# Four-layer graph network: scales taken from weight bounds, operand pairs written straight from PSUM, and two adjacency blocks copied by ScalarE

**Profile.** One profiled execution on the slowest core, in us unless ns is written; L12 is line 12 of the kernel. 1 busy time (PEld: TensorE's weight loads), 2 busy tenths in 40 slices (PEclk: granted clock), 3 DMA queues, 4 the chain that ended last, 5 costly groups with the idle time before them and its releaser, 6 DMA issues.

```text
span 1326.8 us, 32535 instructions
## 1 busy us (share of the span) xinstructions
PE 976.1 (74%) x12016; PEld 739.2 (56%) x12016; DVE 997.8 (75%) x1271; ACT 572.3 (43%) x1383; POOL 629.0 (47%) x445
## 2 busy tenths in 40 slices
PE   4957447777699999999992458787871577666774
PEld 3645346777344444444441458777771577545674
DVE  7894878999455565555436689999998789848996
ACT  2322005666101101101111378787881588706984
POOL 1018888888888788888878889500000000000000
PEclk9978567555799999999995688888885689957998
DMA  7534113555122222222303277877745977505774
GB/s 164 122 95 94 22 26 110 178 181 181 29 73 72 79 78 67 78 79 65 77 2 106 62 250 263 296 262 273 267 154 198 355 271 292 224 0 207 304 287 154
DMA packets 73566, 202.20 MB, mean 152 GB/s; under 512 B 36667, under 2 KB 37467, under 8 KB 73509
## 3 DMA queue, kind: packets, MB, share of 16 engines
q1 hardware_dynamic: 57300, 186.25, 38.7%
q10 hardware_dynamic: 2465, 13.60, 4.4%
q0 software_dynamic: 13744, 1.59, 3.9%
HBM read 155.30 MB, written 45.63 MB: 151 GB/s over the span
## 4 chain that ended last, share of the span: by engine, by line
PE 36%; DVE 35%; issue 17%; DMA 6%; ACT 2%; DVEq 2%; another core or an unknown queue 1%; SPq 0%; ACTq 0%
PE ps L1516 23%; DVE arena L890 4%; DVE arena L856 4%; DVE arena L844 3%; DMA base_room<-ohd_table 3%; DVE arena L865 2%; PE ps L1383 2%; DMA hl_room<-in_edge_attr_dram 2%; DVE arena L933 2%; PE ps L1477 2%; PE ps L1340 2%; DVE arena L870 2%; DVE h_room L870 2%; DVE base_room L1048 1%; PE ps L1370 1%
## 5 line engine op out<-in xcount | busy, mean ns | idle before, releaser
L532 POOL DMA_INDIRECT w_table<-wpa,slot_i x425 | 623.7, 1468 | 218.0 <-issue 218.0
L1516 PE MATMUL ps<-arena,hl_room 125*128 125x500 f16 (+1 forms) x1750 | 344.2, 353 | 11.5 <-DVEq L1112 10.8
L1325 PE MATMUL ps<-arena 125*128 125x64 f16 (+1 forms) x3900 | 234.8, 212 | 79.5 <-ACT arena L572 50.9
L1516 PEld LDWEIGHTS ps<-arena,hl_room 125*128 125x128 f16 x1750 | 155.7, 97 | 172.6 <-DVEq L1111 11.0
L1325 PEld LDWEIGHTS ps<-arena 125*128 125x128 bf16 x3900 | 180.8, 103 | 84.7 <-ACT arena L572 49.9
L675 ACT ACTIVATE part_room<-ps 128x500 f16<-128x500 f32 (+1 forms) x70 | 38.0, 543 | 319.3 <-PE ps L1516 236.1
L1120 DVE SCALAR_TENSOR_TENSOR part_room<-ps,part_room 128x500 f16<-128x500 f32 (+1 forms) x70 | 43.5, 622 | 157.2 <-ACT part_room L675 136.9
L1330 PE MATMUL ps<-arena 125*128 (+1 forms) x1300 | 138.0, 206 | 0.0
L572 ACT ACTIVATE arena<-ps 128x384 f32<-128x384 f32 x325 | 131.0, 506 | 13.4 <-PE ps L1330 9.5
L598 ACT ACTIVATE arena<-ps,part_room 128x64 f32<-128x64 f32 x500 | 107.5, 339 | 25.1 <-PE ps L1325 17.0
L1330 PEld LDWEIGHTS ps<-arena 125*128 125x128 bf16 x1300 | 116.0, 109 | 0.6
(11 more groups left out here) (254 smaller groups left out, 1471.4 us busy)
## 6 DMA issues: line engine op xcount, KB each, us to landing
hl_room<-slot_rows SPq DMA_DIRECT2D x49, 832.0 KB, 4.3
arena<-slot_rows SPq DMA_DIRECT2D x38, 832.0 KB, 15.9
arena<-ohd_table SPq DMA_DIRECT2D x26, 832.0 KB, 4.9
arena<-ohs_table SPq DMA_DIRECT2D x25, 832.0 KB
base_room<-ohd_table SPq DMA_DIRECT2D x24, 832.0 KB, 5.8
hl_room<-in_edge_attr_dram ACTq DMA_DIRECT2D x17, 750.0 KB
ohs_table<-xs_room SPq DMA_DIRECT2D x25, 448.0 KB
ohs_table<-xs_room SPq DMA_DIRECT2D x25, 384.0 KB
```

Of the source, the lines that this page charges most:

```text
L532: pool.indirect_dma_start(w_table, bass.IndirectOffsetOnAxis(slot_i[:, u:u + 1], 0), wpa[:, u], None).then_inc(S[f"w_out{g % 2}"], 16)
L1325: last = pe.matmul(ps[:, m % RING, o:o + b - a], slots[:, k * L:(k + 1) * L], rhs, start=(i == 0), stop=(i == 1))
L1516: last = pe.matmul(ps[:, c, 0:w], hl[0:P, u, s, :], adj[:, s, c * CH * P:c * CH * P + w], start=(s == 0), stop=(s == T - 1))
```

**Starting point.**

| stretch (us from the span's start) | what | TensorE busy | DVE busy | ACT busy | granted clock |
|---|---|---|---|---|---|
| 215 to 332 | adjacency | 89.00 | 105.07 | 77.20 | 0.52 |
| 697 to 762 | end of L0, norm, inputs of L1 | 21.10 | 41.90 | 14.77 | 0.63 |
| 1008 to 1036 | end of L1, norm, inputs of L2 | 2.86 | 21.43 | 3.33 | 0.50 |
| 1156 to 1202 | end of L2, its two weight matrices, norm, inputs of L3 | 22.80 | 23.55 | 5.43 | 0.59 |

**Reference program.**

```python
h = relu(layernorm(x)); x += L0(h)      # 10 steps h = 0.9*norm*(A @ (norm*h)) + 0.1*h0
h = relu(layernorm(x)); x += L1(h)      # q,k,v = h@wq, h@wk, h@wv; exp(clip(q[s].k[d], -10, 10)) attention over edges
h = relu(layernorm(x)); x += L2(h)      # h @ W_self.T + b_self + (sum_e(h[s]*w_e)/deg) @ W_neigh.T + b_neigh
h = relu(layernorm(x)); x += L3(h)      # ci * sum_e sigmoid(edge_attr @ ps_w.T) * (cj*h)[s]
```

**Modification.**

- The last block of each adjacency tile goes to its place by ACT, the overflow block by ACT to a separate room (`spill`); one add over all 25 tiles follows. Degrees are left in 25 columns of PSUM until then.
- The scales come in the setup stage from the largest |weights| (times 64), |edge weight| and |cj|: column maxima are written to HBM, read back to all partitions, reduced, and folded into `wqkv`, `w2` and `wpa`. `spread_top` goes.
- L1's q, k, v go from PSUM to the pair: ACT copies the high part, DVE subtracts for the low one. Transposes and products are interleaved in one plan.
- L2's two matrices are applied to h before the gather (`layer2_inputs`), the self part added to x at once; what followed L2 (join, transposes, product) goes.
- The layer norms before L1, L2 and L3 are split into halves, ACT squares.
- The kernel's many `If`/`Else` pairs become one on each engine.

```diff
+    def squares(n):
+        for k, (a, b) in enumerate(((0, HALF), (HALF, T))):
+            act.wait_ge(S["centred"], 2 * n + k + 1)
+            act.activation(base[:, a:b, :], h[:, a:b, :], ACT.Square).then_inc(S["squared"], 1)
...
     for g in range(6):                     # ACT, adjacency
         act.activation(adj[:, 4 * g:4 * g + 4, bass.ds(d * P, P)], ps[0:P, g, 0:4 * P]..., ACT.Copy)
+    act.wait_ge(S["adj_mm"], d * 7 + 14)
+    act.activation(adj[:, T - 1, bass.ds(d * P, P)], ps[0:P, 6, 0:P], ACT.Copy)
+    act.activation(spill[:, bass.ds(d, 1), :]..., ps[0:P, 6, P:2 * P], ACT.Copy).then_inc(S["adj_taken"], 1)
...
-    def finish(d, used):                   # DVE, adjacency
-        vec.wait_ge(S["adj_mm"], used)
-        vec.tensor_copy(adj[:, T - 1, bass.ds(d * P, P)], ps[0:P, 6, 0:P]).then_inc(S["adj_last"], 1)
-        vec.tensor_copy(deg[:, bass.ds(d, 1)], ps[0:P, 7, 0:1])
-        vec.wait_ge(S["adj_last"], d + 1)
-        vec.wait_ge(S["adj_taken"], d * 6 + 12)
-        vec.tensor_tensor(here, here, ps[0:P, 6, P:2 * P], ALU.add).then_inc(S["adj_done"], 1)
     def next_tile(i, u, out):
         vec.wait_ge(S["adj_used"], i + 1)
         one_hots(i + 1, 0, 1 - u, out)
-        finish(i, i * 7 + 14)
+        vec.wait_ge(S["adj_mm"], i * 7 + 14)
         one_hots(i + 1, 1, 1 - u, out)
...
+    vec.tensor_tensor(own, own, spill[:, 0:T - 1, :], ALU.add)
+    fast(vec.tensor_tensor(own_last, own_last, spill[:, T - 1, :], ALU.add))
...
+    sp.wait_ge(S["top_in"], 1)             # setup, behind the DMA that brings the placed edges back
+    sp.dma_start(top_table.rearrange("(c p) -> p c", p=P), top_in).then_inc(S["top_out"], 16)
+    sp.wait_ge(S["top_out"], 16)
+    sp.dma_start(top_all.rearrange("p c n -> p (c n)"), top_table.partition_broadcast(L)).then_inc(S["top_back"], 16)
...
+    first_norm()                           # DVE, setup
+    vec.wait_ge(S["top_back"], 16)
+    fast(vec.tensor_reduce(tops[:, :], top_all, AX.X, ALU.max))
+    ...                                    # some twenty small steps: fits, wpa, wqkv, w2, backs, bound
     vec.wait_ge(S["place_T"], 3)
...
+    for a, b in halves:                    # layer_norm
+        vec.tensor_tensor(h[:, a:b, :], xs[:, a:b, :], mean..., ALU.subtract).then_inc(S["centred"], 1)
+    for k, (a, b) in enumerate(halves):
+        vec.wait_ge(S["squared"], 2 * n + k + 1)
+        last = vec.tensor_reduce(var[:, a:b], base[:, a:b, :], AX.X, ALU.add)
...
-    fast(vec.tensor_reduce(top_r[0:P, 0:3], kvs..., AX.XY, ALU.max, apply_absolute_value=True))
-    spread_top(P, 3, top[:, :], fast)
-    for i in range(3):
-        low_part(i + 1, kvs[:, :, i * D:(i + 1) * D], top_r[0:P, i:i + 1], i * D, fast)
+    def low_qkv(t, n, b, made):
+        vec.wait_ge(S["high_made"], made)
+        return vec.tensor_tensor(parts[:, t:t + n, 1, :], ps[0:P, b, 0:n * 3 * D]..., parts[:, t:t + n, 0, :], ALU.subtract)
+    def self_and_low(t, n, b, made):
+        vec.wait_ge(S["high_made"], made)
+        vec.tensor_tensor(xs[:, t:t + n, :], xs[:, t:t + n, :], both[:, :, 0:D], ALU.add)
+        return vec.tensor_tensor(parts2[:, t:t + n, 1, :], both[:, :, D:], parts2[:, t:t + n, 0, :], ALU.subtract)
...
+    def attention_inputs():                # TensorE
+        pe.wait_ge(S["h_ready"], 1)
+        fill("l1", lambda t, k, b: pe.transpose(ps[0:D, b, k * P:(k + 1) * P], h[:, t, :], ident[0:P, 0:P]),
+             lambda t, k, b: pe.matmul(ps[0:P, b, k * 3 * D:(k + 1) * 3 * D], hT[:, t, :], wqkv[:, :], start=True, stop=True))
+    def layer2_inputs(n):
+        pe.wait_ge(S["h_ready"], n)
+        fill("l2", lambda t, k, b: pe.transpose(ps[0:D, b, k * P:(k + 1) * P], h[:, t, :], ident[0:P, 0:P]),
+             lambda t, k, b: pe.matmul(ps[0:P, b, k * 2 * D:(k + 1) * 2 * D], hT2[:, t, :], w2[:, :], start=True, stop=True))
...
-    step(vec.tensor_tensor(cat[:, :, D:], agg[:, 0:T, 0:D], per_node(coef), ALU.mult))   # behind L2
-    take(vec, "v", "l2_cat", ...); take(vec, "v", "l2_w", ...); take(vec, "v", "l2_out", ...)
+    add_sums()                             # x += coef * sums
```

More of the change, by code:

```diff
@@ L282, in graph_net @@
         BANKS = [0, 1, 6, 7]
[L283 to L286, removed]
+        TURN = [(t, min(4, T - t)) for t in range(0, T, 4)]
+        WAYS = "vavavav"
+        PLAN = []
+        for layer, per in (("l1", 2), ("l2", 4)):
+            turned = [(layer + "_h", WAYS[g], a, n) for g, (a, n) in enumerate(TURN)]
+            made = [[(layer + "_x", "v", t, min(per, a + n - t)) for t in range(a, a + n, per)] for a, n in TURN]
+            PLAN.append(turned[0])
+            for g in range(len(TURN)):
+                PLAN += turned[g + 1:g + 2] + made[g]
@@ L288, in turn, with made_by, fill @@
         def turn(g):
             return sum(p[1] == PLAN[g][1] for p in PLAN[:g + 1])
-        def fill(stage, emit):
+        def made_by(g):
+            return sum(p[0][2:] == "_x" for p in PLAN[:g + 1])
+        def fill(layer, emit_h, emit_x):
             for g, (name, owner, first, n) in enumerate(PLAN):
[L295 to L300, removed]
@@ L302, in take @@
-        def take(eng, me, stage, copy):
+                if name[:2] != layer:
+                    continue
+                if g >= len(BANKS):
+                    nc.tensor.wait_ge(S["taken_" + PLAN[g - len(BANKS)][1]], turn(g - len(BANKS)))
+                if name == layer + "_x":
+                    h = PLAN.index(next(p for p in PLAN if p[0] == layer + "_h" and p[2] <= first < p[2] + p[3]))
+                    nc.tensor.wait_ge(S["taken_" + PLAN[h][1]], turn(h))
+                for k in range(n):
+                    last = (emit_x if name == layer + "_x" else emit_h)(first + k, k, BANKS[g % len(BANKS)])
@@ L304, in take @@
+                last.then_inc(S["bank_full"], 1)
+        def take(eng, me, layer, copy_h, use_x):
             for g, (name, owner, first, n) in enumerate(PLAN):
-                if name == stage and owner == me:
+                if name == layer + "_h" and owner == me:
                     eng.wait_ge(S["bank_full"], g + 1)
[L307 to L312, removed]
+                    copy_h(first, n, BANKS[g % len(BANKS)]).then_inc(S["taken_" + me], 1)
+                if name == layer + "_x" and use_x is not None:
+                    eng.wait_ge(S["bank_full"], g + 1)
+                    if me == "v":
+                        use_x(first, n, BANKS[g % len(BANKS)], made_by(g)).then_inc(S["taken_v"], 1)
+                    else:
+                        use_x(first, n, BANKS[g % len(BANKS)]).then_inc(S["high_made"], 1)
@@ L408, in load_rows, with store_out @@
                 sp.wait_ge(S[p + "_ohT"], T + free)
+            def store_out():
+                sp.wait_ge(S["out_ready"], 1)
+                for a, b in SPLIT:
+                    sp.dma_start(out.rearrange("(t p) f -> p t f", p=P)[a:b], xs[a:b, :, :]).then_inc(S["out_in"], 16)
+                sp.wait_ge(S["out_in"], 32)
             with sp.If(way < 1):
@@ L435, in _ @@
                 keep_one_hots(T - 1, 0, (T - 1) * 4)
[L436 to L447, removed]
                 with sp.Fori(0, T) as t:
@@ L464, in _ @@
                 sp.dma_start(g_table.rearrange("(t p) f -> p t f", p=P), kvs[:, :, 0:D]).then_inc(S["table_in"], 16)
[L465 to L468, removed]
                 sp.wait_ge(S["table_ready"], K0 + 2)
                 sp.dma_start(g_table.rearrange("(t p) f -> p t f", p=P), h[:, :, :]).then_inc(S["table_in"], 16)
-            with sp.If(way < 1):
-                load_rows("l3", (0,))
-            with sp.Else():
                 sp.wait_ge(S["table_ready"], K0 + 3)
                 sp.dma_start(g_table.rearrange("(t p) f -> p t f", p=P), h[:, :, :]).then_inc(S["table_in"], 16)
[L476 to L479, removed]
+                store_out()
         @block.gpsimd
@@ L579, in body @@
                             act.wait_ge(S["l1_logit"], s - 1)
-                            act.activation(exps, logit, ACT.Exp, scale=top_r[:, 0:1]).then_inc(S["l1_exp"], 1)
+                            act.activation(exps, logit, ACT.Exp, scale=backs[:, 3:4]).then_inc(S["l1_exp"], 1)
                             act.wait_ge(S["l1_low"], s - 1)
@@ L638, in _, with turned_h, chunks @@
             way = path(act)
+            def turned_h(layer, to, x):
+                take(act, "a", layer, lambda t, n, b: act.activation(
+                    to[0:D, t:t + n, :], ps[0:D, b, 0:n * P].rearrange("p (t n) -> p t n", t=n), ACT.Copy), x)
+            def chunks(i):
+                for u in range(2):
+                    for c in range(NCH):
+                        n = u * NCH + c
+                        act.wait_ge(S["mains"], i * (2 * NCH) + (n + 1))
+                        act.wait_ge(S["combined"], i * (2 * NCH) + (n + 1))
+                        w = min(CH, T - CH * c) * P
+                        act.activation(part[:, n % 2, 0, 0:w], ps[:, c, 0:w], ACT.Copy, scale=1 / PSCALE).then_inc(S["part_high"], 1)
```

(148 more changed lines are left out.)

295 lines of the change are left out of this document (118 added, 177 removed).

**Estimate beforehand.** Chains on DVE, not any engine's throughput, were taken to bound the kernel where the change acts. The terms -21 - 2.5 - 14 - 5 - 4 + 2 - 6 + 5 gave -45.5 us: 1284 us, between 1264 and 1305.

**Effect.** Run time went down by 2.7%.

The changed kernel takes 1296.4 us (median of ten runs, 1286.3 to 1299.6) against 1331.05 us for the kernel before on the same chips: ratio 0.9733, 95% interval 0.9705 to 0.9761, that is 34.7 us less. The forecast was 1284 us with 1264 to 1305: the time lies inside the range, 12 us above the forecast. The profiled execution of the changed kernel happened to be its quickest, 1284.52 us (span 1282.4); a second trace, taken with the experiments, lasted 1303.44 us (span 1301.4), so both stand in the table.

What follows compares the result with a forecast made beforehand.

Steps and rivals of the forecast that it cites:

- Behind L2: From the last sums to the next norm, 26.6 us: only sums, scaling and add remain, about 6 us; 21 us saved.
- Ahead of L2: Two products now precede the gather, about 6 us more less the maximum; row transfers held L2 back anyway: 0 to +3.
- Ahead of L1: Maximum, spreading and separate low parts go; pairs written from PSUM while TensorE works leave a short tail: about 14 us saved.
- The branch: The 5.61 us of "issue" at a branch should go with that branch: 5 us saved.
- the norms: Three norms with squares on ACT save about 1.4 us each, 4 in all.
- L3's scale: Behind L2, the scale for L3 goes too: some 2.5 us saved.
- The setup: The maxima's two transfers stand behind DVE's wait for the placed edges, then some twenty small steps: about +5 us.
- The adjacency: One-buffer source one-hots make DVE and TensorE alternate; period falls to about 4.35 us: 9 saved, less 3 for the final add.
- The way to end slower: ACT bounds the adjacency at 5.5 us a tile (+19), setup costs 20, L2's inputs 15, branch and tail gains halve: about 1340 us.

**Why the prediction was right, and where a term was off.**

The kernel became 34.7 us faster (1331.05 to 1296.4 us). The forecast was a sum of 45.5 us less, 1284 us, with 1264 to 1305 as its range: the time lies inside it, and the gain is 11 us smaller than forecast. The main cause of the gain is that layer 2's two weight matrices are now applied ahead of its gather. With that alone put back behind the gather the kernel took 1314.6 us (ratio 0.9877 against 0.9733, and the intervals don't meet), so it is worth 15 to 19 us, about half of the gain. Below, the first trace is the changed kernel's execution of 1284.5 us, the second another one of the same kernel, of 1303.4 us.

- **Behind L2, forecast 21 us saved: right.** Before, 26.65 us lay between L2's last sums and the next norm: join, 25 transposes, and products, with TensorE busy 18.12 of the last 19.00 us and the products at a granted clock of 0.50. Now 5.85 us. With the old order restored it was 26.3 us. The forecast's general picture, that every engine idles between the layers, does not hold for this stretch.
- **Ahead of L2, forecast 0 to 3 us lost because the transfers hold it back: right, at its edge.** From the norm to the last sums of L2 it took 137.65 us before and 140.65 after. The inputs themselves were undersized, at about 6 us more less the maximum that goes: they grew by 9.9 us (7.7 to 17.65), and the transfers hid most of that. With the old order L2 started 13.7 us sooner after its norm and then waited 10.63 us for a transfer of rows, and took 139.93 us.
- **Ahead of L1, forecast 14 us saved: off, it was 6.2** (norm's end to first one-hot 31.1 before, 24.8 after). The step that failed is "writing pairs from PSUM while TensorE works should leave only a few microseconds of tail": it counts the transposes and products as unchanged, 14.5 us before, of which the products are 8.39 us for 50 passes. In turn with transposes, four tiles and four, TensorE was busy 12.00 of 12.00 us at a granted clock of 0.50, 1.2 GHz, and a pass took 0.36 us instead of 0.17. With all transposes put ahead of all products the clock was 1.00, the stretch 14.9 us, and the kernel took 1282.2 us; the tail itself is then as small as forecast. The Trainium skill, "TensorE: Matmul & The Clock Gate", Part 1, says that the default state is throttled and activity releases the throttle, and that the gate has two levels; the levels agree with the 0.50 and 1.00 here, but TensorE was busy through these 24 us and stayed at 0.50, and another order of the same matmuls brought 1.00. The measurement decides.
- **The branch, 5 us, and the norms, 1.4 us each: right.** The idle time of 5.61 us behind L0 is gone; with one branch put back, 5.75 us of it returned. A norm takes 8.8 us instead of 10.3. The Trainium skill, "Advanced Engine Details and Errata", Control Flow Timing, gives about 51 ns for a branch that is always taken and 108 ns for one that compares; the jump over ten unrolled gathers cost some fifty times that here, while a jump over one gather left 0.24 us of idle time. The measurement decides.
- **L3's scale, 2.5 us: right** (norm's end to first one-hot 6.7 before, 4.0 after).
- **The setup, forecast +5: it was +2.8 us** in the first trace, 5.6 in the second. The maxima came back at 116.5 us; TensorE had the placed edges turned at about 117.5, and DVE took them up at 121.2, so of the small steps only the last 3.7 us count.
- **The adjacency, forecast 6 us net: right on the settled loop, less in the time.** The settled tile went from 4.81 to 4.41 us (forecast 4.35; the 4.73 it set out from is one of two periods that alternate, 4.73 and 4.9). The forecast had DVE and TensorE alternate because the source one-hots have one buffer. DVE's 14.3 us of waiting for TensorE bear that out, but only at the low clock: a tile at a granted clock of 1.00 took 3.74 us, all of it DVE's work, and one at 0.50 took 4.29. Adjacency to the scaling of h: 129.95 us before, 117.66 in the first trace, 125.93 in the second, where the second tile alone took 10.6 us. With DVE's copies put back the kernel took 1300.6 us, 4 us more, intervals overlapping.
- **The way to end slower did not come.** ACT was not the adjacency's bound: in the tiles of 4.29 and 3.74 us it was busy 3.30 and 3.54, not 5.5. (The terms named for that end add up to some 1347 us, not 1340.)

That the first trace (44.4 us shorter than the trace before) meets the forecast sum of 45.5 is partly luck: the 7.8 us that lack at L1's inputs are made up by the adjacency, 12.3 us saved for a forecast of 6, and by the setup. The median lies some 12 us above that trace, and the second trace, 19 us longer, has 8.3 of this in the adjacency's first tiles, 4.9 ahead of them and 4.5 in L3. What those first tiles wait for is not settled.

**What to carry to other kernels.**

A linear map that stands behind a gather and on the chain can be moved ahead of it, where the gather's transfers hide it; cost it by the wait that ends last at its new place. Before interleaving two kinds of matmul to overlap their copies, look at the granted clock of each when it runs alone: the overlap can cost more than it saves when the clock never rises. Grouping is no sure remedy either, as the products behind L2 in the kernel before show, at 0.50 right behind 25 transposes; read the clock in the new order too. And a difference between two traces is one draw of each: before single stages are credited with it, a second trace of the same kernel shows which of them repeat.

**What the runs showed that was not expected.**

- TensorE stayed at 0.50 of its clock through 24 us without a real gap, with four transposes and eight passes of products in turn; the same matmuls grouped reached 1.00 after 25 transposes, in both layers. Behind L2 in the kernel before, products of 64 columns fell back to 0.50 after 25 transposes with TensorE busy 5.00 of 5.00 us.
- A tile of the adjacency loop took 3.74 us at a granted clock of 1.00 and 4.29 at 0.50.
- The same program took 4.19 us in one trace and 10.56 in another for the second tile of the adjacency loop (three traces of five of kernels with this loop have the long one), with DVE's wait given as "remote" and TensorE's as "issue".
- A jump over ten unused gathers cost DVE 5.6 to 5.75 us, one over a single gather 0.24 at most; a packet of instructions moved during each of the long ones.
